# Four result buffers, gathers six experts ahead, clamped first ids and held weights in an expert stage

**Profiler page.** The page is one execution under the profiler, slowest core; times in us unless marked ns, Lnnn a source line. Parts: engine busy times, 40 slices in busy tenths (PEclk is TensorE's granted clock), DMA queues, the critical chain, the costliest instruction groups (busy, mean ns, idle before and its releaser), DMA issues. The chain is left out here.

```text
span 1082.1 us, 14518 instructions
## 1 busy us (share of the span) xinstructions
PE 928.0 (86%) x4377; PEld 750.8 (69%) x4377; DVE 769.1 (71%) x1822; ACT 499.9 (46%) x866; POOL 499.6 (46%) x424
## 2 busy tenths in 40 slices
PE   4599999999999999999699999995586877676891
PEld 3377888888887888887488888884464655454670
DVE  5678888888888988888677777766755565464660
ACT  5245555555555555455522222222454454554550
POOL 3357666666666676666000000000645646454442
PEclk9689999999999999999899999997697889888896
DMA  7001011111111111117437544411566768667753
GB/s 279 1 24 55 35 54 55 44 54 54 43 52 44 55 54 45 44 40 282 139 137 253 199 141 141 138 61 51 204 216 181 241 185 247 195 222 215 196 91 39
DMA packets 52759, 130.07 MB, mean 120 GB/s; under 512 B 12376, under 2 KB 14808, under 8 KB 46528
## 3 DMA queue, kind: packets, MB, share of 16 engines
q1 hardware_dynamic: 41248, 114.67, 30.5%
q0 software_dynamic: 11424, 14.33, 7.6%
HBM read 106.53 MB, written 35.91 MB: 132 GB/s over the span
## 5 line engine op out<-in xcount | busy, mean ns | idle before, releaser
L584 POOL TENSOR_TENSOR a_t<-a_t 128x512 f32<-128x512 f32 x80 | 104.2, 1304 | 108.9 <-DVE a_t L367 108.8
L220 PE MATMUL a_PQ<-w_h,a_xT_h 128*128 128x512 f32 x384 | 109.3, 408 | 19.6 <-DVE w_l L354 14.4
L1055 DVE TENSOR_TENSOR w_l<-raw,w_h 128x1024 fp32r<-128x1024 f32 x96 | 114.4, 1220 | 11.7 <-ACT w_h L1048 11.0
L593 POOL TENSOR_TENSOR a_fQ<-a_fQ,a_den 128x512 f32<-128x512 f32 x64 | 87.0, 1359 | 62.9 <-DVE a_den L405 62.9
L1131 POOL DMA_INDIRECT m_xg<-xn2d,si x64 | 76.4, 1193 | 84.1 <-DVE m_a L1243 45.9
L763 PE MATMUL r_PY<-w_h,r_o_h 128*128 128x512 f32 x256 | 105.7, 413 | 9.0 <-DVE r_o_l L854 9.0
L1150 POOL DMA_INDIRECT out<-m_y,si x38 | 71.9, 1892 | 80.3 <-DMA out<-m_y,si 52.9
L220 PE MATMUL a_PQ<-w_l,a_xT_h 128*128 128x512 f32 x384 | 106.1, 399 | 0.0
L220 PE MATMUL a_PQ<-w_h,a_xT_l 128*128 128x512 f32 x384 | 104.7, 395 | 0.0
L1025 POOL TENSOR_SCALAR r_vr<-r_mv 128x1 f32<-128x1 f32 x16 | 8.4, 525 | 207.3 <-DVE r_mv L865 207.3
L763 PE MATMUL r_PY<-w_h,r_o_l 128*128 128x512 f32 x256 | 100.9, 394 | 0.0
(11 more groups left out here) (166 smaller groups left out, 2240.2 us busy)
## 6 DMA issues: line engine op xcount, KB each, us to landing
raw<-in_wgu SPq DMA_DIRECT2D x32, 1024.0 KB
oT<-a_o SPq DMA_DIRECT2D x64, 256.0 KB, 2.4
raw<-in_wd SPq DMA_DIRECT2D x32, 512.0 KB
v_l<-oT SPq DMA_DIRECT2D x11, 1024.0 KB, 6.5
v_h<-oT SPq DMA_DIRECT2D x5, 1024.0 KB, 6.6
out<-r_x SPq DMA_DIRECT2D x18, 256.0 KB, 2.0
a_xin<-in_x SPq DMA_DIRECT2D x16, 256.0 KB, 3.1
v_l<-in_wq SPq DMA_DIRECT2D x4, 1024.0 KB, 12.1
```

Source lines behind the costliest of these rows:

```text
L220: last = eng.matmul(bank[:, :], a[:, k, :], w[:, 4 * i + k, :], start=s == 0 and k == 0, stop=s == 2 and k == 3)
L584: eng.tensor_tensor(t1[:, r % 2, :], t1[:, r % 2, :], t2[:, r % 2, :], ALU.add).then_inc(sm["xr"], 1)
L593: eng.tensor_tensor(q, q, den[:, n % 2, :].unsqueeze(2).broadcast_to([P, 4, P]), ALU.mult).then_inc(sm["fs"], 1)
L1055: eng.tensor_tensor(low, src, high.bitcast(F32), ALU.subtract).then_inc(sm["m_wl"], 1)
```

**Timings so far.**

| | us |
|---|---|
| median of 3 | 1078.43 (1076.66 to 1078.57) |
| the profiled execution's own time | 1083.93 |
| its span | 1082.1 |

**Task.**

```python
def ffn(x):                                  # x: layer-normed, T = 2048 tokens x 512
    scores = softmax(x @ w_cls.T)            # 64 choices: 32 experts and 32 that add nothing
    topk_idx = top_k(scores + bias, 8)
    w = take(scores, topk_idx); w = w / (w.sum(-1) + 1e-20) * 1.5
    w_r = where(topk_idx < 32, w, 0); w_z = where(topk_idx < 32, 0, w)
    # each expert takes at most 256 of its tokens
    gu = einsum("ech,ehf->ecf", buf, w_gate_up)      # 512 -> 2 x 256
    g, u = split(gu, 2)
    y = einsum("eci,eih->ech", silu(g) * u, w_down)  # 256 -> 512
    return scatter_add_over_tokens(w_r * y) * (1 + w_z.sum(-1))
x = x + attention(layernorm(x))
x = x + ffn(layernorm(x))
```

**Change tried.** Result buffers of a tile go from two to four. The gathers run six experts ahead of the scatters and not eight. The buffers of the transposed input go from three experts to two. The gathers of the first tile of the first six experts use `gi`, ids clamped to at least 0, so that every slot gets a row and the buffer need not be cleared; only the six second tiles are cleared, four of them later than before. The weight loads of expert 3 and later begin when the rows of expert 0 have landed. The third part of expert 1's weights is split after the first rows. ScalarE waits for the identity and runs one small Silu early.

```diff
--- before.py
+++ after.py
@@ -619,7 +619,7 @@
                         rstd(c + 1)
 
 
-def routing(nc, sm, x, wo, wc, bias, consts, oT, xn2d, out, si, raw, wgu, wd, w_h_, w_l_, v_h, v_l):
+def routing(nc, sm, x, wo, wc, bias, consts, oT, xn2d, out, gi, si, raw, wgu, wd, w_h_, w_l_, v_h, v_l):
 
 
 
@@ -963,6 +963,7 @@
                                   low8.unsqueeze(1).unsqueeze(3).broadcast_to([P, 4, 8, 16]), ALU.mult).then_inc(sm["r_L"], 1)
                 eng.wait_ge(sm["r_tt"], 1)
                 ids = PX[:, 0:64]
+                eng.tensor_scalar(gi[:, :], ids[:, 0:12], -1.0, 0.0, ALU.add, ALU.max)
                 then(eng.scalar_tensor_tensor(out=id0[:, :], in0=ids, scalar=0.0, in1=dump, op0=ALU.is_equal, op1=ALU.mult))
                 then(eng.scalar_tensor_tensor(out=si[:, :], in0=ids, scalar=-1.0, in1=id0[:, :], op0=ALU.add, op1=ALU.add))
 
@@ -1055,7 +1056,7 @@
     eng.tensor_tensor(low, src, high.bitcast(F32), ALU.subtract).then_inc(sm["m_wl"], 1)
 
 
-def experts(nc, sm, wgu, wd, xn2d, out, si, raw, consts, w_h, w_l):
+def experts(nc, sm, wgu, wd, xn2d, out, gi, si, raw, consts, w_h, w_l):
 
 
     with ExitStack() as ctx:
@@ -1066,15 +1067,16 @@
             return ctx.enter_context(nc.psum_tensor("m_" + name, [P, n], F32))
 
         xg = sb("xg", [P, 6, 2, XW])
-        xT_h = sb("xT_h", [P, 3, 2, 4, P], F32R)
-        xT_l = sb("xT_l", [P, 3, 2, 4, P], F32R)
+        xT_h = sb("xT_h", [P, 2, 2, 4, P], F32R)
+        xT_l = sb("xT_l", [P, 2, 2, 4, P], F32R)
         s = sb("s", [P, 2, 256])
         a = sb("a", [P, 2, 2, 256])
         a_h = sb("a_h", [P, 2, 256], F32R)
         a_l = sb("a_l", [P, 2, 256], F32R)
-        y = sb("y", [P, 2, 2, D])
+        y = sb("y", [P, 4, 2, D])
         spare = sb("spare", [1, 2, 16])
         ident = sb("ident", [P, P])
+        warm = sb("warm", [P, 1])
         PX = [ps("PX0"), ps("PX1")]
         PG = [ps("PG0"), ps("PG1")]
         PA = [ps("PA0"), ps("PA1")]
@@ -1109,6 +1111,7 @@
             @block.sync
             def _(eng):
                 eng.dma_start(ident[:, :], consts[:, 0:128]).then_inc(sm["m_id"], 16)
+                eng.wait_ge(sm["m_g01"], 16)
                 for e in range(3, NE):
                     eng.wait_ge(sm["m_wl"], 3 * (e - 3) + 2)
                     eng.dma_start(raw[e % 3][:, 0:4, :], wgu[e]).then_inc(sm[f"m_wg{e % 3}"], 16)
@@ -1119,19 +1122,20 @@
             def _(eng):
                 regs = flags(eng, "mp")
 
-                def gather(e):
-                    for t in range(2):
-                        i = 2 * e + t
-                        if e < 6:
-                            eng.wait_ge(sm["m_xg"], i + 1)
-                        else:
-                            eng.wait_ge(sm[f"m_a{t}"], e - 5)
-                            if t == 1:
-                                eng.wait_ge(sm[f"m_g1{e % 6}"], 16 * (e // 6))
-                        eng.indirect_dma_start(
-                            xg[:, e % 6, t, :], None, xn2d[:, :],
-                            bass.IndirectOffsetOnAxis(ap=si[:, i:i + 1], axis=0),
-                            bounds_check=T - 1, oob_is_err=False).then_inc(sm[f"m_g{t}{e % 6}"], 16)
+                def gather(e, t):
+
+                    i = 2 * e + t
+                    if e >= 6:
+                        eng.wait_ge(sm[f"m_a{t}"], e - 5)
+                        if t == 1:
+                            eng.wait_ge(sm[f"m_g1{e % 6}"], 16 * (e // 6))
+                    elif t == 1:
+                        eng.wait_ge(sm["m_xg"], e + 1)
+                    ids = gi if e < 6 and t == 0 else si
+                    eng.indirect_dma_start(
+                        xg[:, e % 6, t, :], None, xn2d[:, :],
+                        bass.IndirectOffsetOnAxis(ap=ids[:, i:i + 1], axis=0),
+                        bounds_check=T - 1, oob_is_err=False).then_inc(sm[f"m_g{t}{e % 6}"], 16)
 
                 def no_scatter(e):
 
@@ -1149,14 +1153,16 @@
                     eng.wait_ge(sm[f"m_y{t}"], e + 1)
                     eng.indirect_dma_start(
                         out[:, :], bass.IndirectOffsetOnAxis(ap=si[:, i:i + 1], axis=0),
-                        y[:, e % 2, t, :], None, compute_op=ALU.add).then_inc(sm["m_s0" if t == 0 else f"m_s1{e % 2}"], 16)
-
-                for e in range(8):
-                    gather(e)
+                        y[:, e % 4, t, :], None, compute_op=ALU.add).then_inc(sm["m_s0" if t == 0 else f"m_s1{e % 2}"], 16)
+
+                for e in range(6):
+                    gather(e, 0)
+                    gather(e, 1)
                 for e in range(NE):
                     no_scatter(e)
-                    if e + 8 < NE:
-                        gather(e + 8)
+                    if e + 6 < NE:
+                        gather(e + 6, 0)
+                        gather(e + 6, 1)
                     scatter(e, 0)
                     with eng.If_lt(regs[e % 7], T):
                         scatter(e, 1)
@@ -1188,7 +1194,7 @@
                     steps = [(xT_h, w_h), (xT_h, w_l), (xT_l, w_h)]
                     for i, (x_, w_) in enumerate(steps):
                         for k in range(4):
-                            last = eng.matmul(PG[t][:, :], x_[:, e % 3, t, k, :], w_[:, 4 * (e % 3) + k, :],
+                            last = eng.matmul(PG[t][:, :], x_[:, e % 2, t, k, :], w_[:, 4 * (e % 3) + k, :],
                                               start=i == 0 and k == 0, stop=i == 2 and k == 3)
                     last.then_inc(sm[f"m_gu{t}"], 1)
 
@@ -1233,7 +1239,7 @@
 
                 def x_low(e, t):
                     eng.wait_ge(sm[f"m_xTh{t}"], e + 1)
-                    eng.tensor_tensor(flat(xT_l[:, e % 3, t]), PX[t][:, :], f(flat(xT_h[:, e % 3, t])),
+                    eng.tensor_tensor(flat(xT_l[:, e % 2, t]), PX[t][:, :], f(flat(xT_h[:, e % 2, t])),
                                              ALU.subtract).then_inc(sm[f"m_xTl{t}"], 1)
 
                 def act(e, t):
@@ -1248,11 +1254,17 @@
                     eng.wait_ge(sm[f"m_ah{t}"], e + 1)
                     eng.tensor_tensor(a_l[:, t, :], PA[t][:, 0:256], f(a_h[:, t, :]), ALU.subtract).then_inc(sm[f"m_al{t}"], 1)
 
-                for i in range(12):
-                    eng.memset(xg[:, i // 2, i % 2, :], 0.0).then_inc(sm["m_xg"], 1)
-                w_low(1, (0, 1, 2))
+                def clear(i):
+                    eng.memset(xg[:, i, 1, :], 0.0).then_inc(sm["m_xg"], 1)
+
+                clear(0)
+                clear(1)
+                w_low(1, (0, 1))
                 load_flag(eng, regs, 0)
                 both(eng, regs, 0, x_low, "m_xTl1")
+                for i in range(2, 6):
+                    clear(i)
+                w_low(1, (2,))
                 for e in range(NE + 1):
                     load_flag(eng, regs, e + 1)
                     both(eng, regs, e - 1, a_low, "m_al1")
@@ -1267,6 +1279,8 @@
 
                 def copy(out_, in_, kind):
                     eng.activation(out_, in_, ACT.Copy).then_inc(sm[kind], 1)
+
+                eng.wait_ge(sm["m_id"], 16)
 
                 def w_high(e, parts):
                     if e >= NE:
@@ -1281,9 +1295,9 @@
 
                 def x_high(e, t):
                     eng.wait_ge(sm[f"m_xt{t}"], e + 1)
-                    if t == 1 and e >= 3:
-                        eng.wait_ge(sm["m_gu1"], e - 2)
-                    copy(flat(xT_h[:, e % 3, t]), PX[t][:, :], f"m_xTh{t}")
+                    if t == 1 and e >= 2:
+                        eng.wait_ge(sm["m_gu1"], e - 1)
+                    copy(flat(xT_h[:, e % 2, t]), PX[t][:, :], f"m_xTh{t}")
 
                 def silu(e, t):
                     eng.wait_ge(sm[f"m_gu{t}"], e + 1)
@@ -1299,13 +1313,15 @@
 
                 def weigh(e, t):
                     eng.wait_ge(sm[f"m_yd{t}"], e + 1)
-                    if e >= 2:
-                        eng.wait_ge(sm["m_s0" if t == 0 else f"m_s1{e % 2}"], 16 * (e - 1 if t == 0 else e // 2))
-                    eng.activation(y[:, e % 2, t, :], PY[t][:, :], ACT.Copy).then_inc(sm[f"m_y{t}"], 1)
-
-                w_high(1, (0, 1, 2))
+                    if e >= 4:
+                        eng.wait_ge(sm["m_s0" if t == 0 else f"m_s1{e % 2}"], 16 * (e - 3 if t == 0 else e // 2 - 1))
+                    eng.activation(y[:, e % 4, t, :], PY[t][:, :], ACT.Copy).then_inc(sm[f"m_y{t}"], 1)
+
+                w_high(1, (0, 1))
+                eng.activation(warm[:, :], ident[:, 0:1], ACT.Silu)
                 load_flag(eng, regs, 0)
                 both(eng, regs, 0, x_high, "m_xTh1")
+                w_high(1, (2,))
                 for e in range(NE + 1):
                     load_flag(eng, regs, e + 1)
                     both(eng, regs, e - 1, a_high, "m_ah1")
@@ -1327,10 +1343,11 @@
         w_h = ctx.enter_context(nc.sbuf_tensor("w_h", [P, 24, 512], F32R))
         w_l = ctx.enter_context(nc.sbuf_tensor("w_l", [P, 24, 512], F32R))
```

(5 more changed lines are left out.)

**After the run.**

| | before | after |
|---|---|---|
| median, us | 1078.50 (1076.66 to 1082.49, 4 runs) | 1038.74 (1037.48 to 1044.76, 4 runs) |
| profiled execution, us | 1083.93 | 1039.17 |
| its span, us | 1082.1 | 1037.4 |

The account below looks back on a forecast made before the run. The prediction took a loop through GpSimd and the scatters, no compute engine, as the expert stage's limit. Steps (43 us less) and first scatter (14 us less) gave 57 us less together: 1022 us, range 1002 to 1052.

Parts of the forecast that it names:

- a loop between ScalarE and GpSimd: Expert stage: ScalarE's 91.0 us wait for scatters and GpSimd's 40.9 us wait for products feed each other, 8.70 us per expert.
- Both halves: Expert stage: four buffers and gathers only six ahead take away both halves of the loop; neither alone was priced.
- The step: Expert stage, scatter to scatter: 7.3 us instead of 8.70, each scatter waiting for the one before; 31 x 1.4 = 43 us less.
- The floor: Transfers in the expert stage: busy 0.75 of the time, so 8.7 us hold 6.5 us of them per expert.
- The first scatter: Start of the expert stage: no longer behind gathers of experts 6, 7 and 8, clearing gone; at 786, 14 us less.
- the held weights: Weight loads at the head of the expert stage: holding them costs nothing visible in the sum.

**Why the prediction was right or wrong.**

**The main cause.** The kernel went from 1078.50 to 1038.74 us because a loop between ScalarE and GpSimd was opened. ScalarE could not write a result before the scatter two experts back had landed (91.0 us of waits), and GpSimd could not issue a scatter before a gather that stood ahead of it had the product of two experts later (40.9 us of waits), which only ScalarE's next passes could give. Each waited for the other, and a scatter went out every 8.70 us. After the change the two waits are 11.0 and 0.6 us and the step (from the first scatter of one expert to that of the next, mean of 31) is 7.50 us: 37.1 of the 44.7 us between the two spans. That the mechanism is this loop, the forecast had right; what opens it, it had only in part.

**Both halves needed?** The forecast let the four buffers and the nearer gathers each take away half of the loop and gave no price to either alone. To open a loop one cut is enough: with the buffers alone the kernel took 1041.18 us (step 7.25), with the nearer gathers alone 1039.82 us (step 7.46), ratios 0.965 and 0.9647 against the change's 0.965. With the nearer gathers alone ScalarE still waited 60.9 us for its buffers; that wait did not show in the end time. The two gains are the same microseconds and do not add: with both, and none of the change's start, it took 1045.37 us, if anything more, and TensorE then waited 27.7 us for gathered rows.

**The step, forecast at 7.3 us, was 7.50.** The forecast said that each scatter's wait for the one before to land would be what is left. With odd experts' scatters sent to a second tensor (which is never added back), so that each waits only for the one two back, the kernel took 994.14 us and the step 6.04 us: that wait is the limit of the changed kernel, worth 45 us. It is there for a reason: the Trainium skill, "DMA: Bandwidth & Descriptors", section "Rules for kernel authors", has it that an accumulating transfer reads its destination and writes it later with nothing to hold the bytes in between, so that one must wait for the earlier one's semaphore. No run here let two of them meet on one row.

**The size of the step was partly luck.** The forecast reasoned that a landing beside weight traffic takes up to 8.6 us, that the other landings, which a wait for a product hid, take about 5 us, and took 7.3 between. The trace of the kernel before has longer ones, here 10.8 us from one scatter to the next, which waited for the landing:

```profile
914.46 1.91 POOL L1150 DMA_INDIRECT out<-m_y,si  x1 [0.30 <-issue]
...
925.22 1.63 POOL L1150 DMA_INDIRECT out<-m_y,si  x1 [5.42 <-DMA out<-m_y,si]
```

In the changed kernel the links (from one scatter to the next) beside weights go from 5.2 to over 10 us, and the first 25 steps take 7.91 us on average, well above the 6.8 between 8.6 and 5. The mean over all comes near 7.3 because in the last six, with the weights nearly all loaded, a step takes 5.80 us, which the forecast did not reckon apart.

**What makes a link long.** After the change, scatters at 840.64 and 847.97 stand 7.3 us apart, both released by a landing, and at the end of the kernel, with no weights or gathers left, 4.8 to 5.0 us. With half of the later weights not loaded the step fell to 6.87 us and the kernel to 1014.32 us, so the weights are part of it: 0.63 of 1.46 us. This fits the Trainium skill, "DMA: Bandwidth & Descriptors", section "Queues, rings and completion order", that each engine of the transfers takes turns between the queues it has work for; no run here shows the turns themselves. The remaining 0.83 us a step was not taken apart.

**The floor held where weights move.** The forecast multiplied the transfers' busy share of 0.75 by the step of 8.7 us and took 6.5 us for what they need for each expert. Over the first 25 steps share times step is 0.73 x 9.26 = 6.8 us before and 0.88 x 7.91 = 7.0 after. With the scatters split over two tensors the share reached 1.00 and those steps took 6.46 us. (TensorE was busy 156.8 of these 161.6 us as well, so it may be the floor there.) That the mean step of that kernel is 6.04 us does not contradict it: its last six steps took 4.28 us. The term did not enter the sum.

**The first scatter, forecast at 786 us, came at 792.67.** This is the term that was missed by most: 14 us forecast, 7.5 measured. Two things were left out. The first result itself was not ready before 790.4 us in the kernel before, as ScalarE's timeline shows (its evacuation began at 789.77 and took 0.60 us), so no order of the gathers could bring its scatter to 786 without a faster start:

```profile
789.77 0.60 ACT L1304 ACTIVATE m_y<-m_PY 128x512 f32<-128x512 f32 x1
```

And the ids that start the stage came 4.1 us later, 764.04 and not 759.93, most of it in the projection, where 14 chunks took 2.4 us more. Counted from the ids the first scatter gained 11.6 us: 9.5 with the gathers six ahead alone, and 2.1 more with the change's start.

**The start of the change** (clamped ids, no clearing of first tiles, held weights, early Silu) the forecast priced only within the 14 us, and the held weights at nothing. It gives 2.1 us between ids and first scatter, and in the kernels with the table of clamped ids the ids come about 4 us later (763.6 to 764.5 us, against 759.0 to 760.4 without it). What held weights alone do was not tried. Without all of it, both halves in place, the kernel took 1045.37 us, ratio 0.9685 (0.9635 to 0.9735), which overlaps the change's 0.965 (0.9612 to 0.9687): no effect of it on the whole time is resolved.

**In sum**, 57 us less were forecast and 40 came by the medians (44.7 between the two profiled spans). Of the 12.3 us between 57 and 44.7, 6.5 are the first scatter (14 less 7.5) and 6 the steps (43 less 37.1). The rest up to 40 is the profiled span of the kernel before, which lay further above its median than that of after.

**What to carry to other kernels.**

When two waits feed each other, ask what each cut alone would do before adding their gains: the one that is cheaper in buffers (here, two numbers in the order of the gathers) may give all of it. Behind an opened loop look for the serial chain that remains, and price its link under the traffic that the faster kernel will make, not by the quiet tail: 7.9 us a step beside weights and 4.9 us at the end here. Take means by stretch, with and without that traffic. A result that cannot be ready sooner bounds what a better order of issue can give, so look up when it was ready.

**What the runs showed that was not expected.**

- A busy share of the transfers times the step was a fair measure of their demand, if both are taken over the steps that carry the weights: 6.8 us before, 7.0 after, and 6.46 us measured where the share reached 1.00 (scatters split over two tensors). Taken over all 31 steps, that kernel's 6.04 us would seem to lie below the demand.
- A table of 48 bytes a partition, allocated ahead of the routing stage's buffers, went with a projection of 13.55 us a chunk instead of 13.39, and so did one of 64 bytes. Kernels without it had 13.385 to 13.386 us each time. The cause was not found.
- TensorE's granted clock in the stretch of 820 to 860 us was 0.96 in the changed kernel, 0.87 in the kernel with both halves and the old start, and 1.00 with the scatters split over two tensors; it was busy 36.2, 31.8 and 38.9 us of 40; no run here parts the clock from the waits. With the split scatters it was at its higher level (1.00) over all the first 25 steps.
